# The second attention of a two-layer transformer stack: each group's twelve key units become twelve slots that carry the rest of the work

## What was changed

TensorE, ScalarE and VectorE each walk a group as twelve slots, one for each key unit. TensorE places 1, 2, 1, 2, 1, 2, 1, 2 query units of the next group in the first eight slots and none in the last four, one tile of the outputs of the group before in each of slots 3 to 6, the transpose of the next group's maxima in slot 9, the transpose of the outputs in slot 11, and the projections piece by piece. The probabilities have two buffers, by the parity of the group. The high and low parts of the projected queries and keys hold one half of the heads at a time, and three tiles of the preparation share memory with later ones; the transfers of a half wait for exponentials and the copies wait for the transfers. VectorE normalises the outputs one group later than before, and GpSimd spreads its gathers between the masks of the heads. The output projection of a sequence moves from group 3 of the next one to its group 2, and the second half of the next sequence's query and key projection from group 2 to group 3.

```diff
-    AHEAD = 5
     UNITS = 3 * GH
+    SCORES_AT = (1, 2, 1, 2, 1, 2, 1, 2, 0, 0, 0, 0)
+    TURN_AT, OUTPUTS_AT, KEPT_AT, TURN_OUTPUTS_AT = 9, 3, 7, 11
...
-        prob = sb("prob", [P, GH, HEAD_COLS])
+        prob = sb("prob", [P, 2, GH, HEAD_COLS])
...
@@ TensorE
             def turn_outputs(b, gr):
                 n = b * G + gr
                 pe.wait_ge(o_kept, n + 1)
-                after(pe, m_low, min(n + 2, B * G) if isinstance(n, int) else n + 2)
+                pe.wait_ge(m_low, min(n + 3, B * G) if isinstance(n, int) else n + 3)
                 after(pe, o_normed, n)
...
+            turn_maxima(0, 0)
 
             def body(b, nxt, _):
                 first = isinstance(b, int) and b == 0
                 for gr in range(G):
                     before = (b, gr - 1) if gr else (b - 1, G - 1)
                     following = (b, gr + 1) if gr < G - 1 else (nxt, 0)
...
+                    scored = 0
                     for u in range(UNITS):
+                        for _ in range(SCORES_AT[u] if following[0] is not None else 0):
+                            score_by_query(*following, scored)
+                            scored += 1
+                        if u == TURN_AT and following[0] is not None:
+                            turn_maxima(*following)
+                        if OUTPUTS_AT <= u < OUTPUTS_AT + TB and (gr or not first):
+                            outputs(*before, u - OUTPUTS_AT)
+                        if gr == 0 and u in (0, 1, 8, 10):
+                            project_v(b, (0, 1, 8, 10).index(u))
+                        if gr == 1 and nxt is not None:
+                            if u == 0:
+                                norm.tensor(nxt, free=[(v_kept, 2 * b + 2)])
+                            if u in (2, 8):
+                                project_qk(nxt, (2, 8).index(u))
+                        if gr == 2 and not first:
+                            if u == 0:
+                                turn_heads(b - 1, nxt)
+                            if u in (2, 7, 8, 10):
+                                project_out(b - 1, (2, 7, 8, 10).index(u))
+                        if gr == 3 and nxt is not None and u in (0, 8):
+                            project_qk(nxt, 2 + (0, 8).index(u))
+                        if u == TURN_OUTPUTS_AT and (gr or not first):
+                            turn_outputs(*before)
                         score_by_key(b, gr, u)
-                        if u + AHEAD < UNITS:
-                            ahead(u + AHEAD)
             over_sequences_ahead(pe, body)
...
@@ ScalarE
+            def exponential(b, gr, u):
                 n = b * G + gr
...
+                if u == 0:
+                    after(act, o_done, n - 1)
...
+                        exponential(b, gr, u)
+                        if u == KEPT_AT:
+                            if gr:
+                                keep_outputs(b, gr - 1)
+                            elif not first:
+                                keep_outputs(b - 1, G - 1)
+                        if gr == 0 and u in (8, 11):
+                            keep_values(b, (8, 11).index(u))
+                        if gr == 1 and nxt is not None:
+                            if u == 0:
+                                norm.scalar(nxt, free=[(v_done, 2 * b + 2)])
+                            if u in (3, 9):
+                                high_qk(nxt, (3, 9).index(u))
...
@@ VectorE
+                    maxima_ahead(0, 1, 2)
+                    if gr >= 2 or not first:
+                        normalise(*two_before)
+                    maxima_ahead(3, 4)
+                    if gr == 3 and not first:
+                        add_to_x(b - 1, 1)
+                    if gr == 3 and nxt is not None:
                         low_qk(nxt, 2)
-                    maxima_ahead(3, 4)
+                    if gr == 1 and nxt is not None:
+                        low_qk(nxt, 0)
+                    maxima_ahead(*range(5, UNITS))
+                    if gr == 2 and not first:
+                        add_to_x(b - 1, 0)
+                    if ahead[0] is not None:
+                        low_maxima(*ahead)
                     if gr == 0 and nxt is not None:
                         norm.vector_rows(nxt)
                     if gr == 1 and nxt is not None:
-                        low_qk(nxt, 0)
-                    if gr == 2 and nxt is not None:
+                        low_qk(nxt, 1)
+                    if gr == 3 and nxt is not None:
                         low_qk(nxt, 3)
-                    if gr or not first:
-                        normalise(*before)
-                    maxima_ahead(5)
-                    if gr == 1 and nxt is not None:
-                        low_qk(nxt, 1)
-                    if gr == 3 and not first:
-                        add_to_x(b - 1)
-                    maxima_ahead(*range(6, UNITS))
-                    if following is not None and gr >= 2:
-                        combine(following, range(2 * (gr - 2), 2 * (gr - 2) + 2))
+                    if following is not None and gr in (1, 2):
+                        combine(following, range(2 * (gr - 1), 2 * (gr - 1) + 2))
+                    if following is not None and gr == 3:
+                        stats(following)
```

More of the change, by code:

```diff
@@ L1611, in l1_attention @@
         bias = sb("bias", [P, 2, KT])
-        bv, bv_wide = sb("bv", [P, KT]), sb("bv_wide", [P, KT, P])
+        bv = sb("bv", [P, KT])
         w_out, b_out = sb("w_out", [P, KT, D]), sb("b_out", [P, D])
-        hi, lo = sb("hi", [P, 2, KT, S], F32R), sb("lo", [P, 2, KT, S], F32R)
+        hi, lo = sb("hi", [P, 2, S], F32R), sb("lo", [P, 2, S], F32R)
         qs, ks = sb("qs", [P, HEADS, S], F32R), sb("ks", [P, HEADS, S], F32R)
@@ L1618, in l1_attention @@
         of_head, of_place = sb("of_head", [P, 2, HEADS]), sb("of_place", [P, 2])
-        count_i, count, placed = sb("count_i", [P, S], I32), sb("count", [P, S]), sb("placed", [P, 2, S])
+        placed = sb("placed", [P, 2, S])
         causal = sb("causal", [P, S])
@@ L1626, in l1_attention @@
         o, oT = sb("o", [P, TB, D]), sb("oT", [P, KT, S])
+        count_i, count, bv_wide = oT[:, 0, :].bitcast(I32), oT[:, 1, :], o_raw[:, 0:KT * P].rearrange("p (k q) -> p k q", k=KT)
         c_slot, c_share, c_rows = sb("c_slot", [P, TB, 2], I32), sb("c_share", [P, TB, 2]), sb("c_rows", [P, TB, 2, D])
@@ L1672, in spread_half, with place_maxima @@
                     for dst, src in ((qs, (hi, lo)[part % 2][:, 0]), (ks, (hi, lo)[part // 2][:, 1])):
-                        sp.dma_start(dst[rows, heads, :].bitcast(F32), src[:, half, :].bitcast(F32)).then_inc(spread[half], 16)
+                        sp.dma_start(dst[rows, heads, :].bitcast(F32), src.bitcast(F32)).then_inc(spread[half], 16)
+            def place_maxima(b, gr):
+                sp.wait_ge(m_low, b * G + gr + 1)
+                for i, part in enumerate((m_hi, m_lo)):
+                    sp.dma_start(qs[ROW_M + i:ROW_M + i + 1, gr * GH:(gr + 1) * GH, :].rearrange("o h (t q) -> o (h t) q", t=TB).bitcast(F32),
+                                 part[:, gr % 2, :].bitcast(F32)).then_inc(m_placed[gr], 16)
             spread_half(0, 0)
+            spread_half(0, 1)
+            place_maxima(0, 0)
             def body(b, nxt, _):
+                first = isinstance(b, int) and b == 0
                 for gr in range(G):
[L1680 to L1685, removed]
+                    if gr == 0 and not first:
+                        sp.wait_ge(exp_done, UNITS * G * b)
                         spread_half(b, 1)
                     if gr == 2 and nxt is not None:
+                        sp.wait_ge(exp_done, UNITS * (G * b + 2))
                         spread_half(nxt, 0)
+                    if gr < G - 1:
+                        place_maxima(b, gr + 1)
+                    elif nxt is not None:
+                        place_maxima(nxt, 0)
             over_sequences_ahead(sp, body)
@@ L1704, in gather, with mask @@
                                             bass.IndirectOffsetOnAxis(ap=c_slot[:, t, c:c + 1], axis=0)).then_inc(c_fetched[t], 16)
-            def mask(b, gr):
+            def mask(b, gr, heads):
                 n = b * G + gr
@@ L1710, in mask @@
                                                        pattern=[[0, 2], [1, P]], channel_multiplier=-1)
-                for h in range(GH):
+                for h in heads:
                     wait_apart(pool, exp_done, UNITS * n + 3 * h + 3, (ready, READY))
-                    below(prob[:, h, 0:2 * BANK].rearrange("p (u q) -> p u q", u=2)[:, :, 0:P])
-                    below(prob[:, h, 2 * BANK - P:2 * BANK + P].rearrange("p (u q) -> p u q", u=2)).then_inc(masked, 1)
+                    cols = prob[:, gr % 2, h]
+                    below(cols[:, 0:2 * BANK].rearrange("p (u q) -> p u q", u=2)[:, :, 0:P])
```

(171 more changed lines are left out.)

## The program it belongs to

```python
def _L1_attn_ref(x, W_kqv, b_kqv, W_proj, b_proj, slopes):   # 16 heads of 16
    kqv = x @ W_kqv + b_kqv
    k, q, v = jnp.split(kqv, 3, axis=-1)
    ...
    attn = jnp.einsum('bqhd,bkhd->bhqk', q, k) * (1.0 / jnp.sqrt(jnp.float32(D)))
    bias = slopes[:, None, None] * jnp.tril(rel)              # rel = j - i
    bias = jnp.where(j > i, NEG_INF, bias)
    attn = jax.nn.softmax(attn + bias[None], axis=-1)
    y = jnp.einsum('bhqk,bkhd->bqhd', attn, v).reshape(b, s, e)
    return y @ W_proj + b_proj
...
    x = x + _L1_attn_ref(_layernorm(x, axis=-1), L1_attn_W_kqv, ...)
```

## Where the time went without the edit

| | |
|---|---|
| time, median of 3 runs | 2780.88 us (2774.13 to 2780.99) |
| profiled execution | 2785.48 us, span 2783.8 us |
| TensorE busy | 2353.4 us (85%) |
| VectorE busy | 1209.8 us (43%) |
| ScalarE busy | 681.4 us (24%) |
| maxima, L2051 (VectorE) | 512 instructions, 242.8 us busy |
| scores by query, L1800 (TensorE) | 512, 200.1 us busy |
| scores by key, L1817 (TensorE) | 512, 179.9 us busy |
| exponentials, L1982 (ScalarE) | 384, 189.4 us busy |
| outputs, L1829 (TensorE) | 1024, 93.1 us busy |

### One profiled run, no edit

How to read it: one execution, slowest core, us unless ns; L and a number is a source line. 1 busy time by engine, 2 the same in 40 slices (tenths; PEclk the granted TensorE clock), 3 DMA queues, 4 the chain that set the end, 5 groups by cost and what they waited for, 6 DMA issues and landing times. The chain is left out here.

```text
span 2783.8 us, 36128 instructions
## 1 busy us (share of the span) xinstructions
PE 2353.4 (85%) x10514; PEld 1651.9 (59%) x10515; DVE 1209.8 (43%) x3389; ACT 681.4 (24%) x1269; POOL 550.4 (20%) x748
## 2 busy tenths in 40 slices
PE   5887677660699966899889996989999999999998
PEld 3554344350477743555555554767677777777776
DVE  2443777661233335665566542545422222222234
ACT  1211233310011121444444442211112222122221
POOL 1110233217100023323333221011530000000043
PEclk9998899955799986888888778996999999999999
DMA  6000000042122223333233310004411110101033
GB/s 213 0 0 19 0 1 0 1 166 104 61 64 64 64 68 80 77 73 68 60 72 77 62 32 18 5 33 148 168 63 33 32 34 30 34 32 32 28 91 95
DMA packets 122391, 160.27 MB, mean 58 GB/s; under 512 B 21106, under 2 KB 90546, under 8 KB 122034
## 3 DMA queue, kind: packets, MB, share of 16 engines
q1 hardware_dynamic: 110002, 125.53, 16.1%
q0 software_dynamic: 12288, 33.57, 3.8%
HBM read 75.68 MB, written 49.28 MB: 45 GB/s over the span
## 5 line engine op out<-in xcount | busy, mean ns | idle before, releaser
L1437 PE MATMUL e_up_ps<-e_wgu,e_xT 128*128 x1152 | 344.9, 453 | 0.0
L2051 DVE CUSTOM_DVE_ANT_0 a_s_ps<-a_s_ps,a_causal 128x512 f32<-128x512 f32 (+3 forms) x512 | 242.8, 513 | 222.0 <-PE a_s_ps L1800 211.0
L1543 DVE TENSOR_TENSOR e_h<-e_act_g,e_up_ps 128x344 f32<-128x344 f32 x208 | 106.5, 512 | 476.4 <-PE e_ht_ps L1444 439.8
L1437 PEld LDWEIGHTS e_up_ps<-e_wgu,e_xT 128*128 128x128 f32 x1152 | 219.3, 190 | 103.2
L1470 ACT ACTIVATE e_act_g<-e_up_ps 128x344 f32<-128x344 f32 x208 | 95.1, 457 | 675.2 <-DVE e_h L1543 451.9
L1800 PE MATMUL a_s_ps<-a_ks,a_qs 68*128 68x512 f32 (+3 forms) x512 | 200.1, 441 | 48.2 <-DVE a_most L2051 35.6
L1982 ACT ACTIVATE a_prob<-a_st_ps 128x512 f32<-128x512 f32 (+1 forms) x384 | 189.4, 524 | 109.2 <-PE a_st_ps L1817 107.8
L1817 PE MATMUL a_st_ps<-a_qs,a_ks 128*128 128x512 f32 (+3 forms) x512 | 179.9, 421 | 22.4 <-ACT a_prob L1982 20.1
L1453 PE MATMUL e_y_ps<-e_wd,e_hT 128*128 x864 | 198.5, 380 | 0.0
L1392 POOL DMA_INDIRECT e_wgu<-slots_y,slot x64 | 60.9, 951 | 657.4 <-DMA slots_y<-e_y 609.7
L1800 PEld LDWEIGHTS a_s_ps<-a_ks,a_qs 68*128 68x128 f32 x512 | 106.9, 225 | 126.5 <-DVE a_most L2051 72.2
(11 more groups left out here) (384 smaller groups left out, 3821.7 us busy)
## 6 DMA issues: line engine op xcount, KB each, us to landing
e_xin<-slots_x SPq DMA_DIRECT2D x144, 128.0 KB, 2.0
slots_y<-e_y SPq DMA_DIRECT2D x144, 128.0 KB, 1.7
slots_x<-zero_row SPq DMA_DIRECT2D x1, 9216.0 KB, 27.1
e_w<-in_L_ffn_w SPq DMA_DIRECT2D x16, 512.0 KB, 10.1
a_qs<-a_hi SPq DMA_DIRECT2D x32, 256.0 KB, 5.0
a_ks<-a_hi SPq DMA_DIRECT2D x32, 256.0 KB, 4.6
a_qs<-a_lo SPq DMA_DIRECT2D x32, 256.0 KB, 6.2
a_ks<-a_lo SPq DMA_DIRECT2D x32, 256.0 KB, 7.5
```

What stands on the lines that cost most here:

```text
L1437: last = pe.matmul(up_ps[:, 2 * half_ + u_, 0:H], xT[:, j, k * P:(k + 1) * P], up[:, k, u_, half_ * H:(half_ + 1) * H], start=k == 0, stop ...
L1543: dve.tensor_tensor(h[:, half_ * H:(half_ + 1) * H], act_g[:, :], up_ps[:, 2 * half_ + 1, 0:H], ALU.mult).then_inc(h_kept, 1)
L2051: last = dve.tensor_tensor_reduce(s_ps[:, u % 2, off:off + cols], s_ps[:, u % 2, off:off + cols], causal[:, S - cols:], 1.0, -3.0e38, ALU. ...
```

## Timing with the edit

Change in run time: +0.94%.

The kernel took 2800.0 us (median of 10 runs, 2794.22 to 2826.32) against 2778.77 (10 runs, 2774.13 to 2780.99): a ratio of 1.0094, with a 95% interval of 1.0066 to 1.0122. It is slower by 21 us. The profiled execution took 2796.77 us.

A forecast was written before the change was run, and what follows sets the result against it. The prediction took alternation between engines, none full throughout, to bound the second attention. Groups falling from 18.8 to 15.5 us save 3.3 x 29, or 96 us; longer ramps return about 7, leaving 89: 2692 us, range 2640 to 2765.

The forecast's parts named there:

- the rival without this cause: Second attention: waits in TensorE's fixed order and more work at the lower clock make 19.5 us a group, 2805 us; slower 0.14.
- 15.5 us a group: Second attention's steady groups: 10.8 us for eight slots, 4.2 for four, 0.5 for the maxima's chain, against 18.8 before.
- The mechanism of the gain: Second attention: time is made of alternation, so overlapping exponentials and key units with other work saves 3.3 us a group.
- The exponentials did move beside the outputs of the group before: Second attention: the second probability buffer lets a group's exponentials run beside the previous group's outputs; no separate size given.
- no group's work grew: Second attention: the change removes no arithmetic; VectorE's own work is 11.4 us a group, ScalarE's 8.2.
- the chain of the maxima: Transpose 0.41, copy 0.27, low part 0.27, transfer 2.4 us, ending just before the next group's first key unit; half a microsecond allowed.

## Review

### Why the prediction was wrong

The forecast was 2692 us, faster by 89; the kernel got slower by 21.

**The main cause of the slower time** is VectorE's jump back to the head of its loop over the sequences, which the change put behind the start of a burst of transfers: the eight of 256 KB by which SyncE spreads half of a sequence's projected queries and keys. After each of four jumps VectorE stood for 5.3 and 4.9 us with nothing that the profile's waits name (41.2 us in all). TensorE stood with it, up to 6.6 us at a time, and then ran at a granted clock of 0.50 for about 20 us. With VectorE's sequences written out instead of looped, and nothing else changed, the kernel took 2739.0 us instead of 2800.0, and the waits were gone. So the new order of work is worth 41 us against the kernel before, and the jumps cost 61.

**How much is the jump and how much the burst.** With the loop kept and the DMA engines idle at the jump, VectorE waited 3.0 and 0.8 us; with the burst issued in step with the jump, 2.5 and 2.1; with the burst 2 us ahead of it, 5.3 and 4.9. The times were 2770.4 us (burst held until three key units of the new sequence had their exponentials) and 2767.2 us (the statistics of 2.3 us moved ahead of the low part that sets the burst off). Held until seven had them, the burst came too late for the group that needs it, and the kernel took 2855.7 us. The kernel before had the jump too, and VectorE stood 2.3 us there, but the burst came 4.5 us behind the jump, and without the loop VectorE stood 1.8 us at the same place for scores: written out, the kernel before took 2779.8 us, no change.

**What the wait is for** isn't named by the profile, but the packets of its instruction queue q14 fit VectorE's next instructions. Behind each jump there are three, of 8 KB; VectorE works again 1.9 to 2.7 us after each of the first two starts; and they aren't there where VectorE is written out. With the burst moved back and the DMA engines idle they start 0.9, 3.4 and 5.9 us after the jump, with the burst 2 us ahead of it 2.6, 9.7 and 12.3 us: the packets come later by about as much as VectorE waits longer. That q14 carries VectorE's instructions is still inferred. The Trainium skill, "Runtime: NRT & Kernel Launch", section "Instruction fetch mechanics", states it as a rule: "A taken branch whose target isn't in the current 2-page window forces a DMA fetch of the target page before execution can continue". The runs agree, with 3.8 us for one jump on idle DMA engines and 10.2 behind a burst; the page gives no time.

**The step that failed: the rival without this cause.** I named waits in TensorE's fixed order for maxima, transposed outputs and the norm's rows, and more work at the lower clock, as the way to a slower kernel. The lower clock was there, 0.50 after each stop, but the order of work didn't bring it: without the jumps the clock over 300 us of the stage was 0.96, against 0.81 before the change and 0.83 with it. The loop, and the place of SyncE's burst beside it, stood in the code and entered neither side of the forecast. Before, SyncE issued the burst behind the maxima of the new sequence's first group, whose low part VectorE makes after its jump, so the burst couldn't come ahead of the jump. The change places those maxima a group earlier, moves the last low part of a sequence, which now releases the burst, to the end of its last group, and leaves only the statistics between it and the jump.

**The term that was mis-sized: 15.5 us a group.** From the first transpose of maxima to the last (31 groups), before, with the change, and with VectorE written out:

```profile
core 0: us, PE busy (x) PEld busy (x) DVE busy (x) ACT busy (x) POOL busy (x), PEclk, DMA share, GB/s
1088.30:1663.20 574.90, 517.73 (x2551) 326.61 (x2550) 339.63 (x1276) 250.52 (x490) 169.68 (x320) 0.80 0.31 67
...
1082.65:1675.30 592.65, 494.75 (x2556) 296.01 (x2557) 340.01 (x1264) 240.22 (x487) 168.85 (x318) 0.85 0.29 62
...
1083.40:1616.50 533.10, 468.35 (x2556) 282.81 (x2557) 339.56 (x1264) 239.40 (x487) 169.64 (x318) 0.92 0.32 69
```

That is 18.5, 19.1 and 17.2 us a group. Even where the clock held at 1.00, a sequence of four groups took 65.9 us without the loop (1431.16 to 1497.01), 16.5 a group; I had allowed 15.5. The best groups came to 15.7, but those in which the norm is transposed took 18 to 22 us. VectorE, without the loop, still waited from 1200 to 1600 us 84 us for scores and 37 us for ScalarE's copy of the maxima (about 1.6 us a group, for which the forecast has no term). So of the 89 us of the forecast, 48 weren't in the new order as it is; the 41 that were, and 21 more, went to the jumps.

**The mechanism of the gain was wrong too.** I looked for it in waits that overlap. But in its steady part before, TensorE was busy 67.9 of the 75 us of a sequence, so it had 7 us of idle time, and four groups at 15.5 us are 62 us, less than its busy time. The forecast thus needed shorter matmuls and had no term for them. The rows above show where the 41 us without the loop came from: TensorE's idle time in the stage didn't fall (57 us before, 65 then), its busy time for as many matmuls did (518 to 468 us), with the granted clock up from 0.80 to 0.92. Why the clock held up better in the new order wasn't tested.

**What held.** The exponentials did move beside the outputs of the group before, no group's work grew (241.4 us of maxima against 242.8), and the chain of the maxima was short enough for the next group's first key unit: without the loop TensorE waited 4.1 us for the last transfer from 1200 to 1600 us, about 0.2 us a group, where I had allowed half a microsecond. Two of the four groups of a sequence, away from the jump and the norm, fell from 18.8 to between 15.7 and 17.2 us.

### What to carry to other kernels

Before crediting a tighter schedule, find where each engine jumps back in its loop and what the DMA engines do there: slack that hid the jump is what such a change spends. Put a large burst behind the jump of the engine that sets the pace and not ahead of it, or write that engine's iterations out; here the first gave 30 and 33 us of 2800, the second 61. But not too far behind: held four key units longer, the burst cost TensorE some 10 us a sequence, and the kernel took 2855.7 us. Before forecasting a gain from overlap, also compare it with the idle time of the busiest engine. An idle time put down to "issue" that returns once an iteration, at the same instructions, is a question about the loop and not about the data.

### What the hardware showed

- A jump back on VectorE: 3.03 + 0.76 us idle with quiet DMA engines, 5.30 + 4.95 us behind eight transfers of 256 KB that kept them over 90% busy for about 9 us. The second wait comes a few instructions into the body. Three packets of 8 KB of the instruction queue q14 stand behind each jump, the first 0.9 us after it with quiet engines and 2.6 us behind the burst, the second 3.4 and 9.7 us.
- A stop of 6.6 us on TensorE was followed by about 20 us at a granted clock of 0.50, though from 1415 to 1425 it was busy all the time.
- The same matmuls, spread over twelve slots and without the stops, had a mean granted clock of 0.96 over 300 us of the stage (0.92 from the first transpose of maxima to the last); in two alternating halves they had 0.81 (0.80). The forecast counted no gain from the clock.
